# A hybrid kernel of Mamba, gates and attention: two ramps reordered, softplus' correction moved between engines, and a gate's new state formed in its PSUM bank

### Which function is being tuned?

```python
h = layernorm(x, ln1_g, ln1_b)                       # Mamba block
xz = rmsnorm(h, rms_w) @ in_proj_w                   # -> xi, z
xc = silu(causal_conv(xi, 4 taps))
dbc = xc @ x_proj_w
delta = softplus(dbc[..., :64] @ dt_proj_w + dt_proj_b)
h_t = exp(delta * A) * h_(t-1) + (delta * xc) * B    # scan over 512 steps, 16 states
...
c = sigmoid(x wf + c uf + bf) * c + sigmoid(x wi + c ui + bi) * tanh(x wc + c uc + bc)   # gate recurrence
...
att = softmax(x_h W x_h^T / sqrt(d)); o = att @ (x wv^T + wv_b)                          # attention
```

### What was edited?

- First ramp: the two iterations without a scan are written out as a list of their own for slices 0 and 1. The norms of slice 0 go in halves; slice 1 is loaded into `x_back` beside slice 0; `xc`, exp, log and delta of slice 0 go in halves of 512 columns; relu, 1 + e and the scaling of slice 1 go to VectorE; the first half of delta is sent to DRAM before the second, and the first loads of `ddb` wait for that half alone. VectorE forms the first product of the scan.
- Softplus in the loop: VectorE forms the rounding term in place of `mid0` and takes it off the relu (`mid1`) once 1 + e is there, without waiting for the log. GpSimd then adds the log (it subtracted the rounding term before).
- Gate state: (f + 1) * c is written to f's PSUM bank and not over `c_state`; the new state is formed from there in two halves, and the bank counts as empty after them.
- Second ramp: the first 44 score tiles use four PSUM banks (0, 1, 5, 6) in place of two, and the value projection of slice 0 and its bias come before the scores.

```diff
+            e.dma_start(x_front, x_tile(0)).then_inc(x_in[0], 16)
             e.dma_start(vec, t_in["vec"]).then_inc(w_small, 16)
-            e.dma_start(x_front, x_tile(0)).then_inc(x_in[0], 16)
...
+            e.dma_start(x_back, x_tile(1)).then_inc(x_in[1], 16)
...
+                if b == 0 and j < 4:
+                    e.wait_ge(dd_half, 16)
+                else:
+                    e.wait_ge(dd_sent, 16 * (b + 1))
...
+                dd_first = dd_dram[0].rearrange("(f p) c t -> p f c t", p=P)
+                e.wait_ge(du_half, 1)
+                e.dma_start(dd_first[:, 0], dd_out[:, 0]).then_inc(dd_half, 16)
+                e.wait_ge(du_ok, 1)
+                e.dma_start(dd_first[:, 1], dd_out[:, 1]).then_inc(dd_sent, 16)
+                for j in range(4):
+                    dd_load(0, j)
+                e.wait_ge(xh_ok, 2)
+                e.dma_start(rows_of(xh_dram[1]), x_back).then_inc(xh_sent[1], 16)
+
...
+            def first_scale(k):
+
+                half = tok(T0)[:, 2 * k:2 * k + 2, :]
+                of_two = lambda r: r.unsqueeze(1).to_broadcast([P, 2, D])
+                e.wait_ge(h_raw if k else raw_half, 1)
+                own.up(e.tensor_tensor(half, half, of_two(row("ln1_g")), ALU.mult))
                 e.wait_ge(own.sem, own.n)
-                e.tensor_tensor(tok(T0), tok(T0), over_tiles(row("ln1_b")), ALU.add).then_inc(h_ok, 1)
-                e.wait_ge(h_ok, 1)
-                e.wait_ge(xn_ok, 1)
-                e.tensor_tensor(x_front, x_front, tok(T0), ALU.add).then_inc(xh_ok, 1)
+                e.tensor_tensor(half, half, of_two(row("ln1_b")), ALU.add).then_inc(h_ok if k else h_half, 1)
...
+            def first_relu(f):
+                ring_out(e, "dt", 0, f)
+                e.tensor_scalar(feat(mid1)[:, f, :], ring("dt", 0, f), col("dt_b", f), 0.0, ALU.add, ALU.max).then_inc(relu_ok, 1)
+
+            def first_one(f):
+                e.wait_ge(exp_first, f + 1)
+                e.wait_ge(sz_ok, 1)
+                e.tensor_scalar(dd_out[:, f, 1, :], feat(mid0)[:, f, :], 1.0, None, ALU.add).then_inc(one_ok, 1)
+
+            def first_lost(f):
+
+                e.wait_ge(one_ok, f + 1)
+                e.scalar_tensor_tensor(feat(mid0)[:, f, :], dd_out[:, f, 1, :], 1.0, feat(mid0)[:, f, :], ALU.subtract, ALU.subtract).then_inc(part_ok, 1)
+                e.wait_ge(part_ok, f + 1)
+                e.wait_ge(relu_ok, f + 1)
+                own.up(e.tensor_tensor(feat(mid1)[:, f, :], feat(mid1)[:, f, :], feat(mid0)[:, f, :], ALU.subtract))
+
+            def first_delta(f):
+                ln, w_ = dd_out[:, f, 0, :], dd_out[:, f, 1, :]
+                e.wait_ge(own.sem, own.n)
+                e.wait_ge(soft_ok if f else soft_half, 1)
+                ins = e.tensor_tensor(ln, ln, feat(mid1)[:, f, :], ALU.add)
+                if f == 0:
+                    own.up(ins)
+                    e.wait_ge(own.sem, own.n)
+                else:
+                    ins.then_inc(d_ok, 1)
+                    e.wait_ge(d_ok, 1)
+                e.tensor_tensor(w_, ln, xc[0][:, f, :], ALU.mult).then_inc(du_ok if f else du_half, 1)
...
             def mid_soft(b):
 
-                ln, w_ = dd_out[:, :, 0, :], dd_out[:, :, 1, :]
-                e.wait_ge(soft_ok, b + 1)
-                e.scalar_tensor_tensor(w_, w_, 1.0, feat(mid0), ALU.subtract, ALU.subtract).then_inc(part_ok, 1)
-                e.tensor_tensor(ln, ln, feat(mid1), ALU.add).then_inc(part_ok, 1)
-                if b == 0:
-                    e.wait_ge(part_ok, 2)
-                    e.tensor_tensor(ln, ln, w_, ALU.subtract).then_inc(d_ok, 1)
-                    e.wait_ge(d_ok, 1)
-                    e.tensor_tensor(w_, ln, xc[0], ALU.mult).then_inc(du_ok, 1)
+                e.wait_ge(lin_ok, b)
+                e.scalar_tensor_tensor(feat(mid0), dd_out[:, :, 1, :], 1.0, feat(mid0), ALU.subtract, ALU.subtract).then_inc(part_ok, 1)
+                e.wait_ge(part_ok, 2 * b + 1)
+                e.tensor_tensor(mid1, mid1, mid0, ALU.subtract).then_inc(part_ok, 1)
...
                 for f in range(NF):
                     e.wait_ge(gth_ok, 4 * b + 3 + f)
-                    e.scalar_tensor_tensor(c_state[:, f, :], ring("gf", b, f), 1.0, c_state[:, f, :], ALU.add, ALU.mult).then_inc(r_dve, 1)
-                ring_out(e, "gf", b, 1)
-                e.scalar_tensor_tensor(c_state, c_state, 0.5, feat(X1), ALU.mult, ALU.add).then_inc(c_new, 1)
+                    own.up(e.scalar_tensor_tensor(ring("gf", b, f), ring("gf", b, f), 1.0, c_state[:, f, :], ALU.add, ALU.mult))
+                e.wait_ge(own.sem, own.n)
+                for f in range(NF):
+                    e.scalar_tensor_tensor(c_state[:, f, :], ring("gf", b, f), 0.5, feat(X1)[:, f, :], ALU.mult, ALU.add).then_inc(r_dve, 1)
...
             front_moments(0)
             constants()
-            first_front()
-            for i in range(-1, NB + 2):
+            for k in range(2):
+                first_scale(k)
+            first_sum(0)
+            e.wait_ge(exp_A, 1)
+            e.tensor_scalar(A_neg, A_neg, -1.0, None, ALU.mult).then_inc(set_A, 1)
+            front_moments(1)
+            e.wait_ge(set_bias, 2)
+            for f in range(NF):
+                e.wait_ge(c_init, 1)
+                e.tensor_scalar(c_state[:, f, :], c_state[:, f, :], in_c2[:, f:f + 1], None, ALU.add).then_inc(c_init, 1)
+            for f in range(NF):
+                conv(0, f)
+            for f in range(NF):
+                first_xc(f)
+            e.wait_ge(h_raw, 2)
+            own.up(e.tensor_tensor(tok(T0), tok(T0), over_tiles(row("ln1_g")), ALU.mult))
+            mid_sz(0)
+            e.wait_ge(own.sem, own.n)
+            e.tensor_tensor(tok(T0), tok(T0), over_tiles(row("ln1_b")), ALU.add).then_inc(h_ok, 1)
+            for f in range(NF):
+                first_relu(f)
+            first_one(0)
+            first_one(1)
+            first_lost(0)
+            first_lost(1)
+            for f in range(NF):
+                first_delta(f)
+            first_sum(1)
+            e.wait_ge(w_gate, 64)
+            e.tensor_scalar(uh, uh, 0.5, None, ALU.mult).then_inc(set_gate, 1)
+            e.tensor_scalar(uo, uo, 0.5, None, ALU.mult).then_inc(set_gate, 1)
+            first_bx()
+            for i in range(NB + 2):
                 s, mid, front, back, gate = (0 <= i + d < NB for d in (0, 1, 2, -1, -2))
...
+            def first_square(k):
+                e.wait_ge(h_ok if k else h_half, 1)
+                for t in (2 * k, 2 * k + 1):
+                    ins = e.activation(tok(T1)[:, t, :], tok(T0)[:, t, :], ACT.Square, accum_out=f_sq[:, t:t + 1])
+                if k:
+                    ins.then_inc(sq_ok, 1)
+
+            def first_rms():
+                e.wait_ge(f_rstd, 2)
+                for t in range(NT):
+                    ins = e.activation(tok(mid0)[:, t, :], tok(T0)[:, t, :], ACT.Copy, scale=f_sq[:, t:t + 1])
+                ins.then_inc(m_ok, 1)
...
+            def first_exp(f):
+                ring_done(e, "dt", 0, f)
+                e.activation(feat(mid0)[:, f, :], ring("dt", 0, f), ACT.Abs, bias=col("dt_b", f)).then_inc(r_act, 1)
+                ring_out(e, "dt", 0, f)
+                e.activation(feat(mid0)[:, f, :], feat(mid0)[:, f, :], ACT.Exp, scale=-1.0).then_inc(exp_first, 1)
+
+            def first_ln(f):
+                e.wait_ge(one_ok, f + 1)
+                e.wait_ge(xc_ok, 1)
+                e.activation(dd_out[:, f, 0, :], dd_out[:, f, 1, :], ACT.Ln).then_inc(soft_ok if f else soft_half, 1)
 
...
                 e.wait_ge(sz_ok, b + 1)
-                own.up(e.activation(dd_out[:, :, 1, :], feat(mid0), ACT.Identity, bias=1.0))
-                e.wait_ge(own.sem, own.n)
+                e.activation(dd_out[:, :, 1, :], feat(mid0), ACT.Identity, bias=1.0).then_inc(lin_ok, 1)
+                e.wait_ge(lin_ok, b)
                 e.wait_ge(xc_ok, b + 1)
                 e.activation(dd_out[:, :, 0, :], dd_out[:, :, 1, :], ACT.Ln).then_inc(soft_ok, 1)
...
-            for i in range(-2, NB + 2):
+            e.wait_ge(f_rstd, 1)
+            first_tiles(0, tok(T0), 1, raw_half)
+            first_tiles(1, tok(T0), 1, h_raw)
+            first_square(0)
+            first_square(1)
+            first_tiles(0, x_front, 0, None)
+            first_rms()
+            first_tiles(1, x_front, 0, xn_ok)
+            front_turned(0)
+            e.wait_ge(w_small, 64)
+            c2 = VEC["A_log"][0]
+            e.activation(A_neg, vec[:, c2:c2 + NJ * SG], ACT.Exp).then_inc(exp_A, 1)
+            e.wait_ge(set_bias, 2)
+            e.wait_ge(set_pool, 2)
+            mid_xi(0)
+            front_apply(1)
+            for f in range(NF):
+                first_th(f)
+            mid_z(0)
+            mid_tz(0)
+            mid_dbc(0)
+            front_norm(1)
+            for f in range(NF):
+                first_exp(f)
+            for f in range(NF):
+                first_ln(f)
```

(102 more changed lines are left out.)

92 lines of the change are left out of this document (50 added, 42 removed).

### What does the profiler show before the change?

One profiled execution on the slowest core, in us unless ns is written; L12 is line 12 of the kernel. 1 busy time (PEld: TensorE's weight loads), 2 busy tenths in 40 slices (PEclk: granted clock), 3 DMA queues, 4 the chain that ended last, 5 costly groups with the idle time before them and its releaser, 6 DMA issues.

```text
span 1598.0 us, 17393 instructions
## 1 busy us (share of the span) xinstructions
PE 1375.8 (86%) x5576; PEld 673.0 (42%) x5576; DVE 1180.8 (74%) x1836; ACT 882.0 (55%) x1513; POOL 685.5 (43%) x400
## 2 busy tenths in 40 slices
PE   6624879999998989798975899999999999999994
PEld 2202343635454545454532224444544444444442
DVE  3698898999999988881146888687777777777325
ACT  4564758676776765533121465656565655655633
POOL 2577879788896966751304231302121222200000
PEclk9867889999999999899986899999999999999997
DMA  5516061516152433300216342424333333320144
GB/s 187 180 41 211 28 224 42 210 55 210 55 183 83 151 101 119 118 14 26 66 57 133 77 108 54 107 68 95 81 87 74 88 74 68 81 67 2 40 152 138
DMA packets 93787, 158.05 MB, mean 99 GB/s; under 512 B 8592, under 2 KB 74704, under 8 KB 90576
## 3 DMA queue, kind: packets, MB, share of 16 engines
q1 hardware_dynamic: 93696, 156.94, 33.8%
HBM read 110.91 MB, written 46.01 MB: 98 GB/s over the span
## 4 chain that ended last, share of the span: by engine, by line
PE 60%; DVE 21%; issue 11%; ACT 4%; POOL 2%; DMA 1%; SPq 0%; DVEq 0%; POOLq 0%; ACTq 0%
PE psum L995 25%; PE psum L1956 8%; PE psum L1890 7%; PE psum L1864 6%; DVE psum L548 5%; PE psum L1879 5%; DVE mx L1352 4%; PE psum L1835 4%; PE psum L1040 2%; DVE middle L510 2%; DVE hb L548 1%; DVE hb L551 1%; DVE bg_stats L478 1%; DVE stats L1328 1%; PE psum L2051 1%
## 5 line engine op out<-in xcount | busy, mean ns | idle before, releaser
L1352 DVE TENSOR_REDUCE mx<-psum 128x1 f32<-128x512 f32 x512 | 344.5, 685 | 157.2 <-PE psum L1864 155.4
L1611 ACT ACTIVATE pw<-psum 128x512 f32<-128x512 f32 x512 | 301.8, 598 | 272.3 <-PE psum L1879 269.3
L925 POOL TENSOR_TENSOR hb<-ddb,bcb 128x1024 f32<-128x1024 f32 x128 | 309.6, 2442 | 65.9 <-DVE middle L510 52.2
L548 DVE TENSOR_TENSOR_SCAN psum<-psum,hb 128x512 f32<-128x512 f32 x224 | 261.4, 1212 | 29.8 <-ACT psum L741 17.4
L1864 PE MATMUL psum<-kp,qp 96*128 96x512 bf16 x512 | 203.3, 399 | 36.5 <-DVE mx L1352 22.6
L741 ACT ACTIVATE psum<-ddb,A_neg 128x512 f32<-128x512 f32 x256 | 165.2, 680 | 79.5 <-DVE hb L551 60.1
L1879 PE MATMUL psum<-qp,kp 99*128 99x512 bf16 x512 | 196.8, 386 | 5.3 <-ACT pw L1611 4.6
L1773 POOL TENSOR_TENSOR rstd<-rstd,neg_half 128x4 f32<-128x4 f32 x16 | 16.3, 1017 | 417.6 <-DVE rstd L1337 417.6
L551 DVE TENSOR_TENSOR hb<-psum,bcb 128x1024 f32<-128x1024 f32 x112 | 137.1, 1224 | 3.9
L1890 PE MATMUL psum<-pw,v_sb 128*32 128x512 f32 x1024 | 124.8, 605 | 0.5 <-ACT pw L1611 0.5
L995 PE MATMUL psum<-back,w 128*128 128x512 f32 x256 | 115.3, 605 | 8.3 <-ACT back L757 8.3
(11 more groups left out here) (200 smaller groups left out, 2176.4 us busy)
## 6 DMA issues: line engine op xcount, KB each, us to landing
ddb<-dd SPq DMA_DIRECT2D x64, 512.0 KB, 6.1
bcb<-bc SPq DMA_DIRECT2D x32, 512.0 KB, 6.6
parts<-parts_sb SPq DMA_DIRECT2D x96, 128.0 KB
dd<-dd_out SPq DMA_DIRECT2D x8, 1024.0 KB, 4.8
qp<-parts SPq DMA_DIRECT2D x32, 256.0 KB, 7.7
kp<-parts SPq DMA_DIRECT2D x16, 384.0 KB, 4.5
x_front<-x_dram SPq DMA_DIRECT2D x8, 512.0 KB, 4.1
xh<-x_front SPq DMA_DIRECT2D x8, 512.0 KB, 4.6
```

The costliest lines, as they stand in the source:

```text
L548: e.tensor_tensor_scan(to[:, g, :], a[:, g, :], h[:, g, :], 0.0, ALU.mult, ALU.add).then_inc(scan_ok, 1)
L925: e.tensor_tensor(hb[n % NHB], ddb[k % NSLOT][:, 1:2, :].to_broadcast([P, 2, L]), bcb[q][:, 0, :, :], ALU.mult).then_inc(bx_ok, 1)
L1352: used.up(e.tensor_reduce(mx[u % 2][:, n:n + 1], bank(used.n % 2), AXIS.X, ALU.max))
L1611: e.activation(pw[n % NPW], bank(5 + n % 2), ACT.Exp, scale=HD ** -0.5).then_inc(exp_ok, 1)
```

### How fast was the old version?

| | before |
|---|---|
| time, median of 3 (range) | 1601.88 us (1597.38 to 1602.9) |
| the profiled execution: its own time / its span | 1599.83 us / 1598.0 us |
| TensorE busy | 1375.8 us (86%) |
| VectorE busy | 1180.8 us (74%) |
| ScalarE busy | 882.0 us (55%) |
| GpSimd busy | 685.5 us (43%) |
| mean granted TensorE clock | 0.937 |

### What was predicted before the run?

The first ramp was taken as bound by a chain through all engines, the loop by TensorE, busy over nine tenths from the third iteration. 12 + 7 + 2 - 1 = 20 us gave 1582 us, range 1570 to 1596.

### What happened to the run time?

New time over old: 0.9893, so faster.

The changed kernel takes 1583.46 us (median), the one before beside it 1599.86 us: ratio 0.9893, 95% interval 0.9868 to 0.9919, so it is faster by about 1.1%, clear of the noise: 16.4 us between the medians, 17 us (13 to 21) by the ratio. One of the four executions of the changed kernel took 4457.09 us and is left out of the ratio; the other three took 1580.89 to 1584.47 us. The median is 1.5 us from the predicted 1582 us.

The account below looks back on a forecast made before the run.

Parts of the forecast that it names:

- First ramp: Start to first scan: the first scan starts near 52 us, not 64.41 us, and everything behind it moves by 12 us.
- Second ramp: Attention's first scores: four banks let scores run ahead of VectorE's maxima and the value bias leaves the stretch; 7 us.
- softplus in the loop: Loop, TensorE busy over nine tenths from the third iteration: earlier rounding term gives about 2 us, in the first iterations.
- the gate's bank: Later iteration ends in the loop: bank comes free some 1.3 us later and may hold TensorE; 1 us lost.
- the rounding term: Path to delta before the first scan: two operations of 1.22 us leave it, 2.4 us.
- halves: Before the first scan: halves in norms, xc, log and delta, first half sent alone; estimated at another 6 us.
- GpSimd stretching VectorE: Delta before the first scan: two products took about 3.26 us during GpSimd's scaling; moving it to VectorE saves 4 us.

### Why was the prediction right, and where its terms were off?

The prediction was 1582 us, from 12 us for the first ramp, 7 us for the second, 2 us for softplus in the loop and 1 us lost to the gate's bank. Measured: 1583.46 us for 1599.86 us, ratio 0.9893 (0.9868 to 0.9919). The terms add up to 20 us, taken from 1601.88 us; the gain was 16.4 us, from 1599.86 us. So the time came out closer (1.5 us) than the gain (3.6 us), and that part is luck. In the two traced executions the gain is 15.4 us: 11.4 us at the first scan, 0.3 us more at the last gate state, 6.3 us more at the first shifted score, and 2.6 us given back in the attention.

**The main cause is the two ramps**, the way from the start to the first scan and the first scores of the attention. With only the first ramp changed the kernel took 1591.7 us beside 1600.87 us (ratio 0.9946, 0.9931 to 0.9961); its lead was 11.3 us at the first scan and still 10.8 us at the last gate state. The score ramp fell from 43.4 to 36.8 us in the changed kernel and stayed at 43.2 us with only the first ramp changed.

**First ramp, said to be 12 us: 11.4 us at the first scan.** The size was right, but one link of the argument was wrong. The prediction added up what delta's arithmetic saves (4 us from VectorE no longer sharing with GpSimd, 2.4 us for the rounding term, 6 us for halves) as if each part moved the first scan. For the arithmetic that sum was right: delta's first half left 12.45 us earlier, of which 6.0 us lie before the log's start and 6.45 us behind it. But its way through DRAM took 7.3 us where all of delta took 4.0 us, because the load of the FFN weights delayed the small store of B and C (4.9 for 1.7 us), and the loads of B and C then ran beside delta's stores. With the FFN's two weights (2 x 1 MB) loaded later half of delta took 3.0 us, and the first scan started at 50.85 us and not 53.03 us. With one product more on GpSimd beside delta's arithmetic the store left 2.14 us later and the first scan was no later for it (52.29 us). So the last two microseconds of arithmetic brought nothing here; sending the first half alone was not tried by itself. On the other side stood a second list that the prediction left out: before, ScalarE reached the first decay only at 62.33 us, behind slice 1's norms, and then loaded a table for 1.28 us, though the first load of delta had landed at 61.08 us; in the changed kernel slice 1's norms and that load are done by 49.5 us, ahead of delta's load at 51.77 us. Before:

```profile
61.08 9.28 POOL L925 TENSOR_TENSOR hb<-ddb,bcb 128x1024 f32<-128x1024 f32 x4 [3.32 <-DMA ddb<-dd]
...
62.33 1.28 ACT L741 ACT_TABLE_LOAD   x1
```

and in the changed kernel:

```profile
49.26 0.20 ACT L956 ACTIVATE bg_nb<-neg_half 128x1 f32<-128x1 f32 x1
...
51.77 1.23 DVE L568 TENSOR_TENSOR hb<-ddb,bcb 128x1024 f32<-128x1024 f32 x1 [7.18 <-DMA ddb<-dd]
```

From the landing to the first scan the way fell from 3.3 to 1.3 us. So 3.3 us lost in the store's way stand against 2.1 us won behind the load. The prediction had neither as a term, and that they left only 1.1 us between 12.45 and 11.4 us is luck.

**GpSimd stretching VectorE, said to be 4 us of delta's chain: confirmed as a mechanism.** Before, GpSimd's two scalings of slice 1 lay on delta's last two operations on VectorE, of 3.26 and 3.25 us:

```profile
46.45 2.55 POOL L902 TENSOR_TENSOR front<-front,rows 128x1024 f32<-128x1024 f32 x1 [6.05 <-ACT front L654]
...
49.08 3.21 POOL L904 TENSOR_TENSOR front<-front,rows 128x1024 f32<-128x1024 f32 x1
```

With those scalings moved to VectorE the same two operations took 0.69 us in each half, 2.7 us in all and 3.8 us less. When one GpSimd product was put back beside a VectorE operation on two SBUF tensors, that operation took 2.72 us for 0.69 us. The Trainium skill's page "SBUF — State Buffer", section "Who interferes with whom", says that a VectorE instruction with two SBUF inputs contends with a GpSimd instruction that reads SBUF; the trace agrees (2.72 for 0.69 us).

**Second ramp, said to be 7 us from four banks: 6.6 us, from banks and values together.** The size was right; the step that failed is the reason: the prediction gave the gain to the four banks and only let the value bias leave the stretch, with no price for the value products. Four banks with the value products still among the scores gave a ramp of 41.8 us, the values ahead with two banks 42.1 us, both together 36.8 us, where the kernel before had 43.4 us. A deeper buffer helps only when the producer can run ahead, and TensorE could not while it made values among the scores: there four passes took 1.71 us at the ramp's start, where the granted clock was 0.50 (1.2 of 2.4 GHz; 0.51 in 842 to 846 us), and 0.86 us from 846 us on, where it was 1.00. Ahead of the scores the same products fall into TensorE's wait for the loads, which was 13.60 us before and 9.32 us after.

**Loop, said to be 2 us from softplus less 1 us for the gate's bank: 0.9 us together.** That is the lead at the last gate state, 11.7 us, less the 10.8 us of the kernel with the first ramp alone. The two changes were not run one without the other; by the rows below each has a gain and a loss, and that they cancel is argued from these rows and not shown. Softplus: VectorE's wait for the log is gone, but its last operation now falls beside GpSimd's products. Before, then after (count, min/median/max ns; the ACT lines give VectorE's wait for ScalarE ahead of the operation, us and times):

```profile
L532 DVE SCALAR_TENSOR_TENSOR dd_out<-dd_out,middle x8: 1225/2142/3234, 44.4 to 614.4; 128x1024 f32<-128x1024 f32 x8
...
  ACT dd_out L728: 23.4, 8
```

```profile
L533 DVE TENSOR_TENSOR dd_out<-dd_out,middle x8: 1210/1211/1217, 45.6 to 615.5; 128x1024 f32<-128x1024 f32 x8
```

```profile
L600 DVE SCALAR_TENSOR_TENSOR middle<-dd_out,middle x7: 1531/2401/2707, 100.0 to 600.7; 128x1024 f32<-128x1024 f32 x7
...
  ACT dd_out L856: 1.3, 6
```

```profile
L602 DVE TENSOR_TENSOR middle<-middle x7: 1224/3255/3264, 102.3 to 603.4; 128x1024 f32<-128x1024 f32 x7
```

In the loop 16.3 us of waiting for the log (23.4 less 7.06 in the first ramp) became 1.3 us of waiting for 1 + e, and the second operation went from 1.21 to 3.26 us in the median. Gate state: the operation on two SBUF tensors took 2.1 us (median of eight, 1.22 to 2.61 us) and is now two of 0.69 us that read PSUM; but TensorE waits 1.8 us for the bank at an iteration's end (7.1 us in four, 1.6 us in four before). A full iteration takes 84.63 us and not 84.33 us (granted clock 1.00 in both), one later iteration 84.63 us and not 85.79 us (1.00 and 0.98).

**Not in the sum: 2.6 us given back in the attention of the traced execution.** There a 2.1 us product on GpSimd falls on a 0.27 us subtraction of VectorE, which then takes 2.12 us. A kernel that makes GpSimd wait there keeps a lead of 18.4 us to the last shift in its trace, where the changed kernel has 15.4 us, but its median is 1584.45 us. That this costs the changed kernel time in general is not shown.

### What carries over to other kernels?

When a start-up chain is shortened, look for the next list or queue that holds its end: here stores, loads and a second engine's list stood 1 to 3 us behind the arithmetic, and moving a weight load brought the first scan 2.2 us forward, while 2 us more of arithmetic did not make it later. A buffer made deeper and work taken out of the producer's way can be worth little singly and much together (here 1.6, 1.4 and 6.6 us); undo them one at a time. A wait that is removed from an engine may bring its next operation beside another engine's work: compare durations, not only waits.

### What did the runs show of the hardware that was not expected?

- The first phase's code is the same in the changed kernel and in the one with the values among the scores, yet a full iteration took 84.63 us in one trace and 85.25 us in the other. The granted TensorE clock differs, 1.00 and 0.96 (windows: length, busy us, clock, DMA share, GB/s):

```profile
377.10:461.73 84.63, 78.05 (x288) 41.48 (x288) 79.94 (x95) 58.81 (x100) 68.64 (x41) 1.00 0.38 125
```

```profile
380.25:465.50 85.25, 80.66 (x288) 42.72 (x288) 79.67 (x95) 59.12 (x100) 68.64 (x41) 0.96 0.37 122
```

- The chip alone does not decide this: of two changed kernels timed on one chip, one had 85.25 us at 0.96 (weights later) and one 84.62 us at 1.00 (one product more on GpSimd).
- These 0.6 us an iteration are as large as the loop's own terms, and the last gate state came 2.2 and 4.4 us later in two kernels whose first phase is that of the changed one; so the loop's net of 0.9 us is that of two traces with 1.00 in these iterations and no more.
- A 64 KB store took 4.9 us behind weight loads in the same queue and 1.7 us without them. The Trainium skill's page "DMA: Bandwidth & Descriptors", section "Queues, rings and completion order", says that an issuing engine has one ring on each of the 16 DMA engines, and that descriptors on a DMA engine are consumed in ring order; the trace agrees (4.9 for 1.7 us).
